# A state-space scan on four engines: two more products on GpSimd, half of B's masked copies on ScalarE, rows of C copied two places later

## The chip, the cores and the metric

The kernel runs on one core of one Trainium2 chip. The metric is the device time of one execution in microseconds; the lower the better. The times come from three runs on the chip, the profile from one more execution.

## What is computed

Two layers, each an attention-like block beside a mixture of experts, on 8 sequences of 256 tokens of 128 features. The change lies in the first layer's block, a selective state-space scan. Cut to what matters (256 inner channels, N = 16 states, one sequence is a batch):

```python
delta = softplus(pp[..., :D]);  Bm = pp[..., D:D + N];  Cm = pp[..., D + N:]
A_bar = exp(delta * A)
B_bar = (A_bar - 1.0) / dA * (delta * Bm)
U = X_main * B_bar
H = A_bar_t * H + U_t                  # over the 256 tokens
y_t = einsum('bn,bdn->bd', C_t, H)
Y = Y_ssm * silu(gate)
```

## The kernel before, in words

Five instruction queues are written out by hand (`@block.vector`, `.scalar`, `.gpsimd`, `.tensor`, `.sync`); each engine runs its own queue in order, and counting semaphores (`S[...]`) hold one engine for another. Nothing reorders the queues.

The scan stage runs over 8 batches. A batch has 16 steps; step s stands for the state pair n2 = s//2 (states 2·n2 and 2·n2+1, numbered r = 0, 1) and the half h = s%2 of the 256 channels, one per partition. In a step:

- ScalarE (`main`, line 1518) writes two exponentials `abar`, 128 x 256 each. There are eight buffers, so ScalarE may run up to eight steps ahead of VectorE's scans.
- TensorE (lines 1054, 1056) multiplies the transposed input `xT` with B's masked copies `bd`. For every state and token block, `bd` holds a matrix with B on the diagonal and -B beside it, so that the product gives differences of neighbouring tokens. It has two halves, c = 0 (128 x 129 per state) and c = 1 (128 x 128 used), one per block of 128 tokens. The products go to three rotating PSUM banks, so that the product of step s waits for the scan of step s - 3; in even batches steps 0 and 1 wait for one scan later (`par == 0`).
- VectorE (line 508) runs two scans over 256 tokens, and then, in `mult` for the step before (line 471), multiplies the scanned states in `zb` with C and a constant column, C read from PSUM. That PSUM row is made by TensorE (`c_rows`, line 1042), which broadcasts C over the partitions, one bank per state pair, two banks in turn.
- GpSimd can't read the C rows there, so for odd n2 ScalarE copies the row of r = 1 to SBUF (`scaled_row`, line 1501, one copy per half, into `crow`), and GpSimd makes that product (line 1789). VectorE makes the other six of eight in four pairs of state and half. `mult` waits for the copied row of its pair, since TensorE writes the bank again after it. `scaled_row` stands in ScalarE's queue at steps 5, 9, 13 and at step 1 of the next batch.
- GpSimd adds the two products (line 1792); TensorE sums the adds over the steps (line 1024), six steps later.

Beside this runs the preparation of the next batch: TensorE's `pro1` (lines 991, 994) after step 1, `pro2` (line 1002) after step 4 and `pro3` (line 1008) after step 8; ScalarE's `pro_a` (lines 1464 to 1471) at step 5 and `pro_b` (lines 1479 to 1484) at step 10, which splits C into three bfloat16 parts and waits for residues that GpSimd makes at its steps 3 and 5 (`pro_c`, `pro_m`; lines 1750 to 1761). ScalarE's `pro_c` (line 1490) and `down_a` (line 1508) copy PSUM results out at steps 0 and 2. GpSimd writes `bd` (`pro_bd`, line 1771), both halves of a state pair in two instructions. VectorE's `finish` (lines 480 to 485) stands at step 4 and completes the batch before. In batch 7 GpSimd has a gather by indirect DMA (line 1780) behind each of its last four adds.

Ahead of the stage VectorE completes `delta` (lines 427, 460) while GpSimd writes the first five state pairs of `bd`; ScalarE's first exponential waits for delta.

## Time and profile before

| | |
|---|---|
| median of 3 runs | 692.33 us (690.64 to 694.15) |
| the profiled execution | 693.44 us, its span 691.6 us |
| VectorE (DVE) busy over the span | 510.7 us, 74% |
| TensorE (PE) busy | 550.6 us, 80% |
| GpSimd (POOL) busy | 442.9 us, 64% |
| ScalarE (ACT) busy | 331.7 us, 48% |
| scans (line 508), first to last start | 119.6 to 371.2 us, 256 of them |

Shares of busy time are averages over stages with different limits: the scan stage is somewhat over a third of the span. A step of it is read from the timelines of its engines: which instruction started when, and what it had waited for.

### The profile page before, as it was taken

The numbers are of one execution on the slowest core, as the hardware profiler recorded it, in microseconds if no ns is written. First come the engines' busy times: TensorE is split into PE (matmuls) and PEld (weight loads), VectorE is DVE, ScalarE is ACT, GpSimd is POOL, SyncE is SP. The second block draws the span as 40 slices with busy tenths as digits, with TensorE's granted clock in tenths as the row PEclk, the third lists the DMA queues.
The fourth block names the chain that finished last, engine by engine and source line by source line (L and its number), as shares of the span: only waits on it lengthen the run. The fifth ranks groups of instructions, "written<-read, shape, count | busy, mean of one in ns | idle before, by whom it ended". The sixth has DMA issues, their size and how long they took to land.

```text
span 691.6 us, 12962 instructions
## 1 busy us (share of the span) xinstructions
PE 550.6 (80%) x3447; PEld 409.5 (59%) x3448; DVE 510.7 (74%) x1212; ACT 331.7 (48%) x802; POOL 442.9 (64%) x541
## 2 busy tenths in 40 slices
PE   3588975899899899989785889880476988999990
PEld 2433333767576667767563557560444768999990
DVE  7656589999899989999996642334777637666664
ACT  1733395866566646657530333320483543444430
POOL 3200059899999989999977687787027742545550
PEclk9999996999999999999987689995698989999996
DMA  7999100000000000000300433545941120222116
GB/s 237 180 296 281 38 2 0 1 1 1 1 1 0 0 0 1 0 0 0 121 1 18 119 87 123 170 143 194 358 173 43 49 66 26 55 63 57 52 27 182
DMA packets 55016, 54.81 MB, mean 79 GB/s; under 512 B 7743, under 2 KB 44182, under 8 KB 53952
## 3 DMA queue, kind: packets, MB, share of 16 engines
q1 hardware_dynamic: 49584, 42.57, 20.4%
q0 software_dynamic: 5392, 11.76, 6.4%
q8 instruction: 18, 0.29, 0.2%
q14 instruction: 22, 0.18, 0.1%
HBM read 34.24 MB, written 21.12 MB: 80 GB/s over the span
## 4 chain that ended last, share of the span: by engine, by line
PE 43%; DVE 23%; POOL 14%; issue 8%; ACT 7%; DMA 3%; DVEq 1%; SPq 1%; ACTq 0%; POOLq 0%
DVE arena L508 7%; PE bank L1368 6%; POOL expert_rows L1833 6%; PE bank L1355 6%; PE bank L1054 5%; PE bank L1056 4%; PE bank L1024 4%; POOL bd L1780 3%; PE bank L959 2%; DVE arena L471 2%; PE bank L994 2%; POOL arena L1792 2%; PE bank L1209 1%; DVE bn L310 1%; DVE hbuf L678 1%
## 5 line engine op out<-in xcount | busy, mean ns | idle before, releaser
L508 DVE TENSOR_TENSOR_SCAN arena<-bank,arena 128x256 f32<-128x256 f32 x256 | 160.9, 667 | 5.3 <-issue 5.3
L1518 ACT ACTIVATE arena<-delta,nega 128x256 f32<-128x256 f32 (+1 forms) x256 | 107.6, 499 | 7.6 <-DVE delta L460 5.7
L1792 POOL TENSOR_TENSOR arena<-arena 128x256 f32<-128x256 f32 x128 | 98.2, 771 | 19.1 <-DVE arena L471 14.0
L1054 PE MATMUL bank<-bd,xnw 128*128 128x258 f32 x256 | 84.6, 413 | 14.5 <-DVE arena L508 12.1
L1876 POOL DMA_INDIRECT pair_rows<-w1b,xnT x48 | 50.4, 1051 | 63.1 <-DVE w1b L769 55.4
L1024 PE MATMUL bank<-arena,ident 128*128 128x256 f32 x256 | 79.4, 394 | 9.0 <-POOL arena L1792 6.1
L471 DVE SCALAR_TENSOR_TENSOR arena<-arena,inva,bank 128x256 f32<-128x256 f32 x192 | 82.7, 457 | 0.0
L1771 POOL TENSOR_TENSOR bd<-cfs,btok 128x258 f32<-128x258 f32 x128 | 79.2, 640 | 0.0
L1056 PE MATMUL bank<-bd,xnw 128*128 128x256 f32 x256 | 78.0, 387 | 0.0
L1054 PEld LDWEIGHTS bank<-bd,xnw 128*128 128x128 f32 x256 | 44.1, 192 | 38.2 <-DVE arena L508 19.8
L1501 ACT ACTIVATE hbuf<-bank,inva 128x256 f32<-128x256 f32 x64 | 26.8, 469 | 74.7 <-PE bank L1042 74.5
L1368 PE MATMUL bank<-arena,hbuf 128*128 x384 | 54.7, 285 | 0.8 <-issue 0.3
L1024 PEld LDWEIGHTS bank<-arena,ident 128*128 128x128 f32 x256 | 43.9, 195 | 18.2 <-POOL arena L1792 10.1
L1056 PEld LDWEIGHTS bank<-bd,xnw 128*128 128x128 f32 x256 | 49.8, 195 | 7.6
L1355 PE MATMUL bank<-xsT,xm 128*128 128x128 f32 x384 | 51.1, 276 | 0.5 <-DVE b1s L752 0.5
L1789 POOL TENSOR_TENSOR arena<-arena,hbuf 128x256 f32<-128x256 f32 x64 | 49.3, 770 | 0.9 <-DVE arena L471 0.8
L1368 PEld LDWEIGHTS bank<-arena,hbuf 128*128 128x128 f32 x384 | 46.5, 191 | 3.6 <-issue 2.1
L1833 POOL DMA_INDIRECT expert_rows<-gate,zbuf x32 | 42.4, 1324 | 9.8 <-issue 9.8
L1355 PEld LDWEIGHTS bank<-xsT,xm 128*128 128x128 f32 x384 | 46.6, 192 | 1.0 <-DVE b1s L752 0.8
L1744 POOL COPY hbuf<-xm 128x512 f32<-128x512 f32 (+1 forms) x8 | 4.8, 612 | 60.0 <-ACT gate L1445 60.0
L751 DVE COPY xm<-bd 128x512 f32 x48 | 20.5, 427 | 30.7 <-issue 30.4
L906 PE MATMUL bank<-ident,xnw 128*128 128x128 f32 x32 | 7.8, 392 | 40.3 <-ACT xnw L1578 29.5
(284 smaller groups left out, 1111.7 us busy)
## 6 DMA issues: line engine op xcount, KB each, us to landing
expert_rows<-bd SPq DMA_DIRECT2D x8, 1024.0 KB, 9.8
xnT<-expert_rows SPq DMA_DIRECT2D x4, 1024.0 KB, 5.0
bd<-in_w SPq DMA_DIRECT2D x4, 1024.0 KB, 12.7
arena<-in_w SPq DMA_DIRECT2D x4, 1024.0 KB, 13.4
slots_in<-bd POOLq DMA_DIRECT2D x1, 3120.0 KB, 24.0
xnT<-slots_in SPq DMA_DIRECT2D x48, 65.0 KB, 1.8
xnw<-expert_rows SPq DMA_DIRECT2D x3, 1024.0 KB, 6.5
bd<-in_w SPq DMA_DIRECT2D x8, 256.0 KB, 4.4
```

The costliest lines, as they stand in the source:

```text
L471: m = V.scalar_tensor_tensor(out=zb[:, s % 8, r, :], in0=zb[:, s % 8, r, :], scalar=inva[:, h, n:n + 1], in1=c_bank(n2)[:, r * L:(r + 1) * ...
L508: m = V.tensor_tensor_scan(zb[:, s % 8, r, :], dw_bank(par, s)[:, r * L:(r + 1) * L], abar[:, s % 8, r, :], 0.0, ALU.add, ALU.mult)
L1024: pe.matmul(Y[:, h * L:(h + 1) * L], ident[:, :], zb[:, s % 8, 0, :], start=(s == 0), stop=(s == 15), skip_group_check=True).then_inc(S["p ...
L1054: pe.matmul(o[:, :, 0:P + 1], xT[:, par, 0, h * P:(h + 1) * P], bd[:, par, 0, 2 * n2:2 * n2 + 2, :], start=True, stop=False, skip_group_ch ...
L1056: pe.matmul(o[:, :, P:L], xT[:, par, 1, h * P:(h + 1) * P], bd[:, par, 1, 2 * n2:2 * n2 + 2, 0:P], start=False, stop=True, skip_group_chec ...
L1355: m = pe.matmul(bank[2 * (u % 2) + c // 2][:, c % 2 * P:(c % 2 + 1) * P], w1s[:, u % 2, c * P:(c + 1) * P], xsT[:, u % 2, :], start=True, ...
L1368: m = pe.matmul(bank[6 + u % 2][:, 0:P], hT[:, u % 2, c * P:(c + 1) * P], w2r[:, bass.ds(e, 1), c, :], start=(c == 0), stop=(c == HC - 1))
L1518: m = nc.scalar.activation(abar[:, s % 8, r, :], delta[:, h, bass.ds(b * L, L)], ACT.Exp, scale=negs[:, h, n:n + 1])
L1771: m = nc.gpsimd.tensor_tensor(bd[:, par, c, n, :], bid[:, None, :].broadcast_to([P, 2, P + 1]), btok[:, par, c, n, None].broadcast_to([P, ...
L1792: nc.gpsimd.tensor_tensor(zb[:, s % 8, 0, :], zb[:, s % 8, 0, :], zb[:, s % 8, 1, :], ALU.add).then_inc(S["q_ready"], 1)
L1833: nc.gpsimd.indirect_dma_start(out=moe[e], out_offset=bass.IndirectOffsetOnAxis(ap=idx[:, 4 * e + q:4 * e + q + 1], axis=0), in_=ye[:, e % ...
L1876: nc.gpsimd.indirect_dma_start(out=yd, out_offset=bass.IndirectOffsetOnAxis(ap=xs[:, u, P:P + 1].bitcast(I32), axis=0), in_=ys[:, u % 4, : ...
```

## The change

GpSimd makes three products of eight, VectorE five: a table `by_pool` gives GpSimd r = 1 of pairs 1 and 5 and both products of pairs 3 and 7. ScalarE copies six rows per batch instead of four, into four buffers in turn, and does so two steps later in its queue (7, 11, 15 and 3 of the next batch). It also writes the second half of `bd` (`half_bd`), as 128 x 128 copies with a scale per partition, at steps 13 to 15 of the batch before and at steps 0, 1, 2, 4 and 6; `pro_b` moves from step 10 to step 12. GpSimd writes the first half only. TensorE waits for both halves. Two semaphores of other stages become one.

```diff
+        def by_pool(n2):
+            return () if n2 % 2 == 0 else (1,) if n2 % 4 == 1 else (0, 1)
...
             def mult(b, s):
...
-                dve.wait_ge(S["crow_ready"], b * 4 + (n2 + 1) // 2) if n2 or later(b, 1) else None
+                dve.wait_ge(S["crow_ready"], b * ROWS_B + row_of(n2)) if n2 or later(b, 1) else None
                 dve.wait_ge(S["ab_free"], b * 16 + (s + 9))
-                for r in range(1 if n2 % 2 else 2):
+                m = None
+                for r in range(2):
+                    if r in by_pool(n2):
+                        continue
...
-                m.then_inc(S["p_ready"], 1)
+                if m is None:
+                    dve.wait_ge(S["p_ready"], b * 16 + (s + 2))
+                    dve.sem_inc(S["p_ready"], 1)
+                else:
+                    m.then_inc(S["p_ready"], 1)
...
                         pe.wait_ge(S["bd_ready"], b * 8 + n2 + 1)
+                        pe.wait_ge(S["half_ready"], b * 8 + n2 + 1)
...
+            def scaled_row(b, par, n2):
+
+                act.wait_ge(S["cbc_ready"], b * 8 + n2 + 1)
+                for r in by_pool(n2):
+                    n, u = 2 * n2 + r, row_of(n2, r) - 4
+                    if u >= 0:
+                        act.wait_ge(S["q_ready"], b * 16 + (2 * taken_at[u] + 2))
+                    elif later(b, 1):
+                        act.wait_ge(S["q_ready"], b * 16 + (2 * taken_at[u + ROWS_B] + 2 - 16))
+                    for h in range(NH2):
+                        m = nc.scalar.activation(crow_at(par, n2, r)[:, h, :], c_bank(n2)[:, r * L:(r + 1) * L], ACT.Copy,
+                                                 scale=inva[:, h, n:n + 1])
+                    m.then_inc(S["crow_ready"], 1)
+
+            def half_bd(b, par, n2):
+
+                if n2 == 0:
+                    act.wait_ge(S["pro_bte"], b + 1)
+                    if not (isinstance(b, int) and b < 2):
+                        act.wait_ge(S["dw_ready"], b * 16 - 16)
+                for n in (2 * n2, 2 * n2 + 1):
+                    m = nc.scalar.activation(bd[:, par, 1, n, 0:P], bid[:, 0:P], ACT.Copy, scale=btok[:, par, 1, n:n + 1])
+                m.then_inc(S["half_ready"], 1)
...
-                    if s in (5, 9, 13):
-                        scaled_row(b, (s - 5) // 4)
-                    if s == 1 and not (isinstance(b, int) and b == 0):
-                        scaled_row(b - 1, 3)
+                    if s in (7, 11, 15):
+                        scaled_row(b, par, (s - 5) // 2)
+                    if s == 3 and not (isinstance(b, int) and b == 0):
+                        scaled_row(b - 1, 1 - par, 7)
+                    if s in (0, 1, 2, 4, 6):
+                        half_bd(b, par, (0, 1, 2, 4, 6).index(s) + 3)
...
-                        if s == 10:
+                        if s == 12:
                             pro_b(b + 1, 1 - par)
+                        if s > 12:
+                            half_bd(b + 1, 1 - par, s - 13)
...
+            for n2 in range(3):
+                half_bd(0, 0, n2)
             act.wait_ge(S["dve_link"], dve_at["delta"])
...
-                for c in range(2):
-                    m = nc.gpsimd.tensor_tensor(bd[:, par, c, n, :], bid[:, None, :].broadcast_to([P, 2, P + 1]),
-                                                btok[:, par, c, n, None].broadcast_to([P, 2, P + 1]), ALU.mult)
-                m.then_inc(S["bd_ready"], 1)
+                nc.gpsimd.tensor_tensor(bd[:, par, 0, n, :], bid[:, None, :].broadcast_to([P, 2, P + 1]),
+                                        btok[:, par, 0, n, None].broadcast_to([P, 2, P + 1]), ALU.mult).then_inc(S["bd_ready"], 1)
```

How it moves the queues, at two places. First ScalarE in batch 0, from the exponentials of step 4 (line 1518; 1553 in the changed kernel) on. L1501 (1526) copies a row of C, L1464 to L1471 (1483 to 1490) is `pro_a`, L1537 a half copy of B. Before:

```order
L1518 ACTIVATE arena<-delta,nega 128x256 [waits ab_free]
L1518 ACTIVATE arena<-delta,nega 128x256
L1518 ACTIVATE arena<-delta,nega 128x256 [waits ab_free]
L1518 ACTIVATE arena<-delta,nega 128x256
L1501 ACTIVATE hbuf<-bank,inva 128x256 [waits cbc_ready]
L1501 ACTIVATE hbuf<-bank,inva 128x256
L1464 ACTIVATE xnw<-bank 128x512 [waits pro_x]
L1465 ACTIVATE bcur<-bank,colv 16x256
```

and now:

```order
L1553 ACTIVATE arena<-delta,nega 128x256 [waits ab_free]
L1553 ACTIVATE arena<-delta,nega 128x256
L1537 ACTIVATE bd<-cfs,btok 128x128 x2
L1553 ACTIVATE arena<-delta,nega 128x256 [waits ab_free]
L1553 ACTIVATE arena<-delta,nega 128x256
L1483 ACTIVATE xnw<-bank 128x512 [waits pro_x]
L1484 ACTIVATE bcur<-bank,colv 16x256
L1486 ACTIVATE ccur<-bank,colv 16x256
L1490 ACTIVATE csp<-ccur 16x256 [waits ee]
L1553 ACTIVATE arena<-delta,nega 128x256 [waits pro_xe,ab_free]
L1553 ACTIVATE arena<-delta,nega 128x256
L1537 ACTIVATE bd<-cfs,btok 128x128 x2
```

The copied row of pair 1 stood behind the exponentials of step 5; now `pro_a`, two more steps of exponentials and half copies stand ahead of it, and steps 0, 1 and 2 have half copies too.

Second, VectorE at pair 3 of batch 0, from the product of step 5 on. SCALAR_TENSOR_TENSOR at L508 (526) is a scan, at L471 (485) a product. Before:

```order
L471 SCALAR_TENSOR_TENSOR arena<-arena,inva,bank 128x256
L508 SCALAR_TENSOR_TENSOR arena<-bank,arena 128x256 [waits p_free,dw_ready,ab_ready]
L508 SCALAR_TENSOR_TENSOR arena<-bank,arena 128x256
L471 SCALAR_TENSOR_TENSOR arena<-arena,inva,bank 128x256 [waits ab_free,crow_ready,cbc_ready]
L508 SCALAR_TENSOR_TENSOR arena<-bank,arena 128x256 [waits p_free,dw_ready,ab_ready]
L508 SCALAR_TENSOR_TENSOR arena<-bank,arena 128x256
L471 SCALAR_TENSOR_TENSOR arena<-arena,inva,bank 128x256 [waits ab_free,crow_ready,cbc_ready]
```

and now:

```order
L485 SCALAR_TENSOR_TENSOR arena<-arena,inva,bank 128x256
L526 SCALAR_TENSOR_TENSOR arena<-bank,arena 128x256 [waits p_free,dw_ready,ab_ready]
L526 SCALAR_TENSOR_TENSOR arena<-bank,arena 128x256
L526 SCALAR_TENSOR_TENSOR arena<-bank,arena 128x256 [waits p_ready,ab_free,cbc_ready,crow_ready,p_free,dw_ready,ab_ready]
L526 SCALAR_TENSOR_TENSOR arena<-bank,arena 128x256
```

The products of pair 3 are gone from between the scans, and the next scan carries the waits that they had, the one for the copied rows among them.

## Rows read from the trace of the kernel before

**Rows 1.** Busy time, scan stage: length, PE, PEld, DVE, ACT, POOL, granted clock, DMA.

```profile
111.00:372.00 261.00, 232.91 (x1080) 170.83 (x1079) 253.41 (x482) 154.56 (x385) 240.32 (x353) 0.97 0.03 9
```

**Rows 2.** Timeline of VectorE in batches 4 and 5: start, length, line, count, idleness before.

```profile
245.80 1.27 DVE L508 TENSOR_TENSOR_SCAN arena<-bank,arena 128x256 f32<-128x256 f32 x2 [1.39 <-issue]
...
248.93 0.46 DVE L471 SCALAR_TENSOR_TENSOR arena<-arena,inva,bank 128x256 f32<-128x256 f32 x1
...
255.65 1.26 DVE L508 TENSOR_TENSOR_SCAN arena<-bank,arena 128x256 f32<-128x256 f32 x2
...
257.60 1.25 DVE L508 TENSOR_TENSOR_SCAN arena<-bank,arena 128x256 f32<-128x256 f32 x2
...
259.15 1.26 DVE L508 TENSOR_TENSOR_SCAN arena<-bank,arena 128x256 f32<-128x256 f32 x2
...
276.65 1.25 DVE L508 TENSOR_TENSOR_SCAN arena<-bank,arena 128x256 f32<-128x256 f32 x2
...
279.77 0.45 DVE L471 SCALAR_TENSOR_TENSOR arena<-arena,inva,bank 128x256 f32<-128x256 f32 x1
```

**Rows 3.** Timeline of TensorE: the first product of step 1 in batches 4 and 5.

```profile
240.59 0.70 PE L1054 MATMUL bank<-bd,xnw 128*128 128x258 f32 x2 [0.38 <-DVE arena L508]
...
270.96 0.70 PE L1054 MATMUL bank<-bd,xnw 128*128 128x258 f32 x2 [0.38 <-DVE arena L508]
```

**Rows 4.** Waits in the scan stage: us in total, times, longest.

```profile
ACT hbuf L1501 <- PE bank L1042: 74.5, 28, 11.3
```

**Rows 5.** Groups of instructions in the scan stage, GpSimd: count, busy us, mean ns, idleness before.

```profile
L1771 POOL TENSOR_TENSOR bd<-cfs,btok 128x258 f32<-128x258 f32 x121 | 72.1, 616 | 0.0
...
L1789 POOL TENSOR_TENSOR arena<-arena,hbuf 128x256 f32<-128x256 f32 x62 | 47.8, 771 | 0.8 <-DVE arena L471 0.8
```

**Rows 6.** Groups of instructions over the whole span, ScalarE, shapes kept apart.

```profile
L1518 ACT ACTIVATE arena<-delta,nega 128x256 f32 x128 | 54.1, 499 | 1.1 <-ACT csp L1471 1.0
...
L1501 ACT ACTIVATE hbuf<-bank,inva 128x256 f32<-128x256 f32 x64 | 26.8, 469 | 74.7 <-PE bank L1042 74.5
...
L1490 ACT ACTIVATE hbuf<-bank 128x512 f32<-128x512 f32 x8 | 4.7, 583 | 0.0
...
L1578 ACT ACTIVATE xnw<-acc,bn 128x128 f32<-128x128 f32 x8 | 3.3, 478 | 0.0
...
L1422 ACT ACTIVATE ltri<-cfs 128x128 bf16<-128x128 f32 x1 | 0.3, 296 | 0.0
```

**Rows 7.** Timeline of ScalarE in batches 4 to 6: `pro_a`, exponentials, the last piece of C.

```profile
248.07 0.60 ACT L1464 ACTIVATE xnw<-bank 128x512 f32<-128x512 f32 x1
...
250.06 3.30 ACT L1518 ACTIVATE arena<-delta,nega 128x256 f32 x8 [0.26 <-ACT csp L1471]
...
259.58 0.41 ACT L1484 ACTIVATE csp<-cres 16x256 bf16<-16x256 f32 x1 [2.62 <-POOL cres L1761]
...
290.05 0.41 ACT L1484 ACTIVATE csp<-cres 16x256 bf16<-16x256 f32 x1 [2.66 <-POOL cres L1761]
...
322.37 0.41 ACT L1484 ACTIVATE csp<-cres 16x256 bf16<-16x256 f32 x1 [2.77 <-POOL cres L1761]
```

**Rows 8.** Timelines of VectorE, GpSimd and ScalarE at the start of the stage.

```profile
101.84 0.68 DVE L427 TENSOR_TENSOR delta<-delta,arena 128x512 f32<-128x512 f32 x1
...
110.52 7.90 DVE L460 TENSOR_TENSOR delta<-delta,arena 128x512 f32<-128x512 f32 x8
...
125.80 0.46 DVE L471 SCALAR_TENSOR_TENSOR arena<-arena,inva,bank 128x256 f32<-128x256 f32 x1
...
111.72 8.89 POOL L1771 TENSOR_TENSOR bd<-cfs,btok 128x258 f32<-128x258 f32 x10
...
118.56 4.90 ACT L1518 ACTIVATE arena<-delta,nega 128x256 f32<-128x256 f32 x12 [5.74 <-DVE delta L460]
```

**Rows 9.** Timelines of GpSimd and TensorE at the end of batch 7.

```profile
372.64 0.73 POOL L1789 TENSOR_TENSOR arena<-arena,hbuf 128x256 f32<-128x256 f32 x1
...
377.25 1.22 PE L1024 MATMUL bank<-arena,ident 128*128 128x256 f32 x2 [1.47 <-POOL arena L1792]
```

More of the change, by code:

```diff
@@ L289, in dw_bank, with row_of, crow_at @@
             return bank[(s + par) % 3]
+        def by_pool(n2):
+            return () if n2 % 2 == 0 else (1,) if n2 % 4 == 1 else (0, 1)
+        ROWS_B = sum(len(by_pool(n2)) for n2 in range(N // 2))
+        def row_of(n2, r=None):
+            return sum(len(by_pool(m)) for m in range(n2)) + (by_pool(n2).index(r) if r is not None else len(by_pool(n2)))
+        def crow_at(par, n2, r):
+            return crow[:, (row_of(n2, r) + ROWS_B * par) % 4, :, :]
         def c_bank(n2):
@@ L1493, in _ @@
             ymt = z2p[:, :, :].rearrange("p b l -> p (b l)")
-            def scaled_row(b, k):
-                act.wait_ge(S["cbc_ready"], b * 8 + 2 * k + 2)
-                if later(b, 1):
-                    act.wait_ge(S["q_ready"], b * 16 + 4 * k - 12)
-                for h in range(NH2):
-                    m = nc.scalar.activation(crow[:, k, h, :], c_bank(2 * k + 1)[:, L:2 * L], ACT.Copy,
-                                             scale=inva[:, h, 4 * k + 3:4 * k + 4])
-                m.then_inc(S["crow_ready"], 1)
+            taken_at = [n2 for n2 in range(N // 2) for r in by_pool(n2)]
+            def scaled_row(b, par, n2):
[18 more added lines that the diff above has]
+                m.then_inc(S["half_ready"], 1)
             def down_a(b, par):
@@ L1551, in _ @@
             main(7, 1, False)
-            scaled_row(7, 3)
+            scaled_row(7, 1, 7)
             down_a(6, 0)
@@ L1599, in _ @@
             m.then_inc(S["act_link"], 1)
-            act.wait_ge(S["vm_zero"], 1)
+            act.wait_ge(S["tables_ready"], 2)
             for b in range(NB):
@@ L1632, in ret_out @@
                 nc.scalar.activation(retT[:, bass.ds(b * L, L)], bank[6 + par][:, 0:L], ACT.Copy).then_inc(S["r_free"], 1)
-            act.wait_ge(S["parity_ready"], 1)
+            act.wait_ge(S["tables_ready"], 1)
             qk_out(0, 0)
@@ L1730, in _ @@
             link(nc.gpsimd.tensor_tensor(parity[:, :], colv[:, C_HEAD:C_HEAD + 4], colv[:, C_HEAD + 4:C_HEAD + 8], ALU.add))
-            nc.gpsimd.tensor_tensor(parity[:, 0:2], parity[:, 0:2], parity[:, 2:4], ALU.add).then_inc(S["parity_ready"], 1)
+            nc.gpsimd.tensor_tensor(parity[:, 0:2], parity[:, 0:2], parity[:, 2:4], ALU.add).then_inc(S["tables_ready"], 1)
             pool.wait_ge(S["norm_ready"], 4)
@@ L1787, in main @@
                     pool.wait_ge(S["p_ready"], b * 16 + s + 3)
-                    if s // 2 % 2:
-                        nc.gpsimd.tensor_tensor(zb[:, s % 8, 1, :], zb[:, s % 8, 1, :], crow[:, s // 4, s % 2, :], ALU.mult
+                    n2, h = s // 2, s % 2
+                    done = by_pool(n2)
+                    for r in done:
+                        nc.gpsimd.tensor_tensor(zb[:, s % 8, r, :], zb[:, s % 8, r, :], crow_at(par, n2, r)[:, h, :], ALU.mult
                                                 ).then_inc(S["z_ready"], 1)
-                        pool.wait_ge(S["z_ready"], b * 8 + 2 * (s // 4) + s % 2 + 1)
+                    if done:
+                        pool.wait_ge(S["z_ready"], b * (2 * ROWS_B) + (2 * row_of(n2) - (1 - h) * len(done)))
                     nc.gpsimd.tensor_tensor(zb[:, s % 8, 0, :], zb[:, s % 8, 0, :], zb[:, s % 8, 1, :], ALU.add
@@ L1845, in _ @@
             pool.wait_ge(S["added1"], 64 * (E0 // 2))
-            nc.gpsimd.memset(vmf, 0.0).then_inc(S["vm_zero"], 1)
+            nc.gpsimd.memset(vmf, 0.0).then_inc(S["tables_ready"], 1)
             pool.wait_ge(S["ld_late"], 22 * 16)
```

2 lines of the change are left out of this document (1 added, 1 removed).

## Prediction

> **What bounds the kernel now.** Read the busy time by stretch first [rows 1]. In the scan stage, 111 to 372 us, VectorE is busy 253.4 of 261.0 us, GpSimd 240.3, TensorE 232.9, ScalarE 154.6. The change touches this stage alone, so the question is what ends each step there. The timeline of VectorE gives the steps [rows 2]: a step with two products goes from 255.65 to 257.60, 1.95 us; one with a single product from 257.60 to 259.15, 1.55 us. The second product costs 0.40, and by the same price a step without any costs 1.15.
>
> VectorE isn't the bound everywhere. TensorE builds the next batch's transposed input and its B and C (`pro1`) in one piece, after step 1 of a batch. In an even batch the first matmul of step 1 waits for the last scan of the batch before; it starts at 240.59, and the scan of step 2 can start only at 245.80, after 1.39 us of idleness [rows 2, 3]. From that start to that scan TensorE needs 5.2 us. In an odd batch the same matmul waits for one scan earlier: it starts at 270.96, the scan of step 2 at 276.65 [rows 2, 3], 5.7 us later, so only 0.5 us are spare.
>
> ScalarE idles 74.5 us, all of it waiting for rows of C [rows 4]. That is room, but the change fills it twice: with work, and with a longer way from one wait to the next.
>
> **The change, part by part.** Sixteen steps per batch; step s holds state pair s//2, half s%2.
>
> *VectorE* loses both products of pairs 3 and 7 where it had one: four products of 24 per batch, 1.6 us at 0.40.
> - Pair 3 (steps 6, 7): 0.8 per batch, nothing in its way; TensorE's product for step 9 stands ready well ahead there.
> - Pair 7 (steps 14, 15) lies in front of `pro1`. Into an even batch it gives nothing: the last scan and `pro1`'s 5.2 us fix the scan of step 2, and VectorE waits longer than its 1.39. Into an odd batch it gives the spare 0.5.
> So VectorE and TensorE alone would save 1.3 into each of the four odd batches and 0.8 into each of the three even ones.
>
> *GpSimd* takes four products per batch at 0.77 (3.1 us) and drops eight of sixteen writes of B's copies at 0.62 (4.9 us): 1.8 lighter per batch [rows 5]. It keeps up; its adds reach TensorE several steps before they are due. The Trainium skill ("GPSIMD Engine Reference", section 4.1, Engine selection) says the opposite of this move: elementwise work belongs on VectorE, GpSimd being about twice as slow. The prices agree (0.77 against 0.40); the sum by that rule alone is the fourth rival.
>
> *ScalarE* gains four row copies and sixteen half copies of 128 columns per batch. An exponential takes 0.499 [rows 6], eight of them 3.30 us [rows 7], so 0.40 from start to start: neighbours overlap by 0.10. A row copy is 0.37 (0.469 less 0.10). A half copy isn't in the trace: 128 columns, scaled by a column. The nearest rows are 128 columns with no such operand, 0.296, and with two, 0.478 [rows 6]: 0.20 to 0.38 from start to start. I take 0.29, the middle. The exponentials lead there too: by those two rows an operand costs 0.09, so 512 columns at 0.583 against 256 at 0.469 less 0.09 make 0.8 ns a column, and 0.40 less 128 columns is 0.30. The Trainium skill ("ScalarE: Activation LUTs", section What ACT_TABLE_LOAD costs) prices such an instruction at 186 ns, 0.833 ns a column and 93 ns an operand, less 93 ns overlap: an estimate of 0.293, and the sum by it would be the same.
>
> Work per batch on ScalarE grows from 19 to about 26 of 31 us. That would fit. But there is a cycle. In `pro_b` it waits for GpSimd's residue of C (releases at 259.58, 290.05, 322.37 [rows 7]); GpSimd makes it after its fifth add, which waits for VectorE's product of step 5. From the release up to the copied row of pair 1 of the next batch ScalarE now has, in order: the last piece of C 0.41; 11 pairs of exponentials 8.8; eight pairs of half copies 4.64; eight row copies 2.96; `pro_c` 0.48 (0.583 less 0.10) [rows 6]; `down_a` 0.37, taken as a row copy; `pro_a` 1.99 (248.07 to 250.06 [rows 7]); and 0.1 of latency: 19.8 us. VectorE waits for that row before the product of step 2, and from that product to the next release it is 259.58 - 248.93 = 10.65 us in an even batch and 290.05 - 279.77 = 10.28 in an odd one [rows 2, 7]. So no batch goes round faster than 30.1 into an odd and 30.45 into an even one. Before, the distances are 30.47 and 32.32. Into an odd batch VectorE and TensorE would come down to 29.2; ScalarE holds them at 30.1, so 0.4 is saved, not 1.3. Into an even one 31.5 is above 30.45, and the 0.8 stands.
>
> *The start.* In batch 0 ScalarE has no lead: it begins at 118.56, when delta is done [rows 8]. Ahead of the row of pair 1 there are now eight pairs of exponentials (6.4), five pairs of half copies (2.9) and `pro_a` (1.99), then two row copies (0.84): done at 130.7. VectorE's product of step 2, which waits for it and has all scans queued behind it, began at 125.80 [rows 8]. It is 4.9 late. Something comes back: eight adds for delta took 7.90 beside ten of GpSimd's writes in 8.89 [rows 8], 0.99 each; such an add alone took 0.68 [rows 8]. With five writes GpSimd is done by 116.2, and some 2.3 adds gain 0.3 each: -0.7. Into batch 1 I take VectorE's full 1.3 off: while VectorE stands, GpSimd clears what it is behind, and so releases ScalarE earlier after VectorE's product. At worst it is the 0.4 of the other odd batches.
>
> *The end.* In batch 7 GpSimd puts a gather behind each of the last four steps and paces them: its product of step 14 starts at 372.64, and TensorE's last sum at 377.25 waits for it [rows 9]. Steps 14 and 15 each gain a product of 0.73: +1.5, and nothing covers it, for the rest of the layer stands behind this sum. Pair 3 of batch 7 still gives 0.8.
>
> *At no cost:* TensorE's new wait for ScalarE's half stands ahead of the matmuls, row copies and sums of a pair, but the first half of a batch is written about 2 us after the release, at some 261.4 by the trace's clock, and TensorE comes to it a step ahead of 270.96 [rows 3]. Without that lead, each microsecond late would stop TensorE's whole queue. `pro_a` two instructions earlier frees TensorE's `pro2` sooner, beside VectorE's work. The shared table semaphore moves nothing.
>
> **The sum:** +4.9 - 0.7 (start) - 1.3 (into batch 1) - 3 x 0.4 (other odd batches) - 3 x 0.8 (even ones) - 0.8 + 1.5 (batch 7) = 0.0, rounded. The profiled execution took 693.4 us (span 691.6), 1.1 above the median 692.33; from the median I forecast **692.4**.
>
> **The rivals.**
> 1. *A half copy costs as much as the row with two operands*, 0.38. The cycle is 1.4 longer: 31.5 into an odd batch, 1.0 more than before where 0.4 was saved; into an even one 31.9, saving 0.4; into batch 1 about nothing; the start 0.9 worse. +5.8 - 0.7 - 0.1 + 3.0 - 1.2 - 0.8 + 1.5 = +7.5: **700**. It decides from about 0.32 on, where an odd batch is no faster than before. For it: the only 128-column rows with column operands on SBUF data are the dear ones. Against: the exponential's price.
> 2. *A half copy costs 0.20.* Cycle 18.3, no brake: +4.0 - 0.7 - 4 x 1.3 - 2.4 - 0.8 + 1.5 = -3.6: **688.8**.
> 3. *Every product taken from VectorE counts*: neither `pro1` nor ScalarE takes any back; only start and end remain. +4.2 - 8 x 1.6 + 1.5 = -7.1: **685.2**. For it: VectorE's 97% in the stage. Against: the 1.39 us ahead of step 2.
> 4. *GpSimd becomes the bound* at the bursts of two products. Eight batches times 3.1 are 24.6 us; its idle time in the stage is 261.0 - 240.3 = 20.7; if the dropped writes lay where they hid anyway, 3.9 spill over: **696**. Against: the writes dropped stand in the same queue between the same adds.
> That the change doesn't reach the instructions is excluded by the order of the queues.
>
> **How the numbers follow.** A measurement here tells about 0.5% (3.5 us) from no change. Forecast 0.42 (own range 689.5 to 695.5), rival 1 0.22, rival 2 0.16, rival 3 0.16, rival 4 0.04. Faster by over 0.5% (below 688.9): rival 3, half of rival 2, a little of the forecast, 0.27. Slower (above 695.8): nearly all of rival 1, rival 4, some of the forecast: 0.28. Within: 0.45. The range reaches from rival 3 to rival 1, the price of a half copy being its widest unknown: 685 to 700.
>
> **What would show it.** Right: scan steps of about 1.15 without products; VectorE idle some 5 us once, near 126 us, waiting for ScalarE's row; again about 0.9 in each later odd batch ahead of the product of step 2; the idleness ahead of step 2 in even batches up from 1.39 to about 2.2; ScalarE's wait for rows of C down to a small part of 74.5; TensorE's last sum about 1.5 later after VectorE's last scan. Wrong: half copies far from 0.29 from start to start; no stop in batch 0; GpSimd named ahead of TensorE's sums in mid-stage; another stage's length changed by more than a microsecond.

## The result, and the profile after

The changed kernel took 695.42 us (median of 10 runs, 693.93 to 697.22) against 692.13 of the kernel before (10 runs): a ratio of 1.0051 with the interval [1.0035, 1.0066]. It is slower by about half a per cent, 3.0 us above the forecast, inside the range of 685 to 700 and by 0.1 us inside the forecast's own, 689.5 to 695.5. The profiled execution took 695.23 us, its span 693.4.

Busy time in the scan stage, columns as in [rows 1]:

```profile
111.00:376.00 265.00, 231.41 (x1079) 172.60 (x1078) 242.69 (x451) 202.35 (x545) 225.97 (x320) 0.96 0.03 9
```

VectorE lost 10.7 us of work and GpSimd 14.4 [rows 1], ScalarE gained 47.8, and the stage didn't get shorter. So no engine's sum of work sets it. Where the time went shows in the releases, ScalarE's last piece of C [rows 7]. Timeline of ScalarE after the change, the first release (batch 0's own), those in batches 3 to 5, and the last:

```profile
110.97 0.41 ACT L1503 ACTIVATE csp<-cres 16x256 bf16<-16x256 f32 x1 [1.87 <-POOL cres L1802]
...
230.49 0.41 ACT L1503 ACTIVATE csp<-cres 16x256 bf16<-16x256 f32 x1 [2.05 <-POOL cres L1802]
...
262.86 0.41 ACT L1503 ACTIVATE csp<-cres 16x256 bf16<-16x256 f32 x1 [2.05 <-POOL cres L1802]
...
293.31 0.41 ACT L1503 ACTIVATE csp<-cres 16x256 bf16<-16x256 f32 x1 [2.05 <-POOL cres L1802]
...
325.40 0.41 ACT L1503 ACTIVATE csp<-cres 16x256 bf16<-16x256 f32 x1 [2.13 <-POOL cres L1802]
```

From release to release, and from the last one to the last sum that VectorE's `finish` takes (378.58 us before, 381.65 after), one execution of each:

| stretch | before, us | after, us | change | forecast |
|---|---|---|---|---|
| first release to the one in batch 0 (start) | 22.79 | 26.54 | +3.75 | +4.2 |
| into batch 1 | 30.44 | 30.16 | -0.28 | -1.3 |
| into batches 3 and 5 | 30.48, 30.47 | 30.45, 30.45 | -0.03, -0.02 | -0.4 each |
| into batches 2, 4 and 6 | 31.78, 32.31, 32.32 | 32.37, 32.37, 32.09 | +0.59, +0.06, -0.23 | -0.8 each |
| into batch 7 and its end | 56.21 | 56.25 | +0.04 | +0.3 |
| sum | 266.80 | 270.68 | +3.9 | 0.0 |

The loss at the start came nearly as forecast; the gains in the middle did not come. The two executions also differ outside these stretches, by -0.8 us ahead of the first release (110.97 for 111.78) and -1.3 behind the last sum (311.7 for 313.0). What lies behind the last sum takes 309.9 to 314.5 us in the runs of this document, so that is no more than they scatter. Timeline of VectorE in batch 0, and around the entries of batch 4 (even) and batch 5 (odd), beside [rows 2, 8]:

```profile
109.70 7.49 DVE L471 TENSOR_TENSOR delta<-delta,arena 128x512 f32<-128x512 f32 x8
...
129.49 0.48 DVE L485 SCALAR_TENSOR_TENSOR arena<-arena,inva,bank 128x256 f32<-128x256 f32 x1 [4.67 <-issue]
...
243.59 2.43 DVE L526 TENSOR_TENSOR_SCAN arena<-bank,arena 128x256 f32<-128x256 f32 x4 [0.61 <-DVEq L489]
...
248.24 1.27 DVE L526 TENSOR_TENSOR_SCAN arena<-bank,arena 128x256 f32<-128x256 f32 x2 [1.45 <-issue]
...
250.19 1.26 DVE L526 TENSOR_TENSOR_SCAN arena<-bank,arena 128x256 f32<-128x256 f32 x2
252.49 0.48 DVE L485 SCALAR_TENSOR_TENSOR arena<-arena,inva,bank 128x256 f32<-128x256 f32 x1 [1.03 <-ACT hbuf L1526]
...
276.36 2.43 DVE L526 TENSOR_TENSOR_SCAN arena<-bank,arena 128x256 f32<-128x256 f32 x4 [1.01 <-ACT arena L1553]
...
279.48 1.26 DVE L526 TENSOR_TENSOR_SCAN arena<-bank,arena 128x256 f32<-128x256 f32 x2
...
282.93 0.48 DVE L485 SCALAR_TENSOR_TENSOR arena<-arena,inva,bank 128x256 f32<-128x256 f32 x1 [0.24 <-ACT hbuf L1526]
...
291.32 3.58 DVE L526 TENSOR_TENSOR_SCAN arena<-bank,arena 128x256 f32<-128x256 f32 x6
```

Two kinds of stop are new. At 129.49, 252.49 and, briefly, 282.93 VectorE waits for pair 1's copied row. At 243.59 and 276.36 it stands ahead of the scan of step 0, held by the rows of pair 7, whose products it no longer makes. Timeline of ScalarE with those rows, `pro_a`, and a half copy between two exponentials:

```profile
128.59 0.81 ACT L1526 ACTIVATE hbuf<-bank,inva 128x256 f32<-128x256 f32 x2
...
241.58 1.55 ACT L1526 ACTIVATE hbuf<-bank,inva 128x256 f32<-128x256 f32 x4
...
247.34 0.60 ACT L1483 ACTIVATE xnw<-bank 128x512 f32<-128x512 f32 x1 [2.03 <-PE bank L1012]
...
251.55 0.82 ACT L1526 ACTIVATE hbuf<-bank,inva 128x256 f32<-128x256 f32 x2
...
264.12 0.68 ACT L1537 ACTIVATE bd<-cfs,btok 128x128 f32<-128x128 f32 x2
264.70 0.89 ACT L1553 ACTIVATE arena<-delta,nega 128x256 f32 x2
...
273.96 1.54 ACT L1526 ACTIVATE hbuf<-bank,inva 128x256 f32<-128x256 f32 x4
...
281.99 0.81 ACT L1526 ACTIVATE hbuf<-bank,inva 128x256 f32<-128x256 f32 x2
```

The line at 247.34 is the one that the prediction overlooked: `pro_a` of the even batch waits 2.03 us for TensorE's `pro1`, and pair 1's row (251.55) stands behind it. Timeline of TensorE there, the first product of step 1 [rows 3] and `pro1`, whose last matmul ends at 247.08:

```profile
243.03 0.70 PE L1073 MATMUL bank<-bd,xnw 128*128 128x258 f32 x2 [0.38 <-DVE arena L526]
...
245.18 1.90 PE L1012 MATMUL bank<-hbuf,wll 128*16 128x256 f32 x8
```

At the end of batch 7, GpSimd's products of step 15 and TensorE's last sum [rows 9]:

```profile
378.06 1.41 POOL L1830 TENSOR_TENSOR arena<-arena,hbuf 128x256 f32<-128x256 f32 x2
```

```profile
380.32 1.22 PE L1042 MATMUL bank<-arena,ident 128*128 128x256 f32 x2 [2.14 <-POOL arena L1834]
```

### The profile page after: what moved, and what is told of

Its sections match the earlier page's. It is cut to its first block, busy times and chain, and to the rows that moved or that the text cites. A ratio compares the mean times of both kernels' runs of the same rounds, so it can differ in the third digit from the quotient of the medians.

```text
span 693.4 us, 13148 instructions
## 1 busy us (share of the span) xinstructions
PE 547.6 (79%) x3447; PEld 411.0 (59%) x3448; DVE 498.6 (72%) x1180; ACT 379.5 (55%) x962; POOL 427.2 (62%) x509
## 4 chain that ended last, share of the span: by engine, by line
PE 39%; DVE 17%; POOL 12%; issue 8%; ACT 4%; DMA 2%; DVEq 1%; SPq 0%; POOLq 0%; ACTq 0%
PE bank L1387 6%; DVE arena L526 6%; PE bank L1374 6%; POOL expert_rows L1875 6%; PE bank L1073 5%; PE bank L1042 4%; PE bank L1075 4%; POOL bd L1819 3%; DVE arena L485 3%; PE bank L1012 2%; PE bank L1228 1%; DVE hbuf L696 1%; PE bank L1060 1%; PE bank L1026 1%; ACT arena L1553 1%
## 5 line engine op out<-in xcount | busy, mean ns | idle before, releaser
L526 DVE TENSOR_TENSOR_SCAN arena<-bank,arena 128x256 f32<-128x256 f32 x256 | 159.2, 668 | 10.6 <-issue 5.9
L1553 ACT ACTIVATE arena<-delta,nega 128x256 f32<-128x256 f32 (+1 forms) x256 | 112.6, 502 | 9.3 <-DVE arena L526 3.9
L1834 POOL TENSOR_TENSOR arena<-arena 128x256 f32<-128x256 f32 x128 | 96.7, 760 | 27.4 <-DVE arena L485 15.0
L1830 POOL TENSOR_TENSOR arena<-arena,hbuf 128x256 f32<-128x256 f32 x96 | 71.8, 762 | 10.9 <-DVE arena L485 10.7
L485 DVE SCALAR_TENSOR_TENSOR arena<-arena,inva,bank 128x256 f32<-128x256 f32 x160 | 68.6, 460 | 8.4 <-issue 4.7
L1073 PEld LDWEIGHTS bank<-bd,xnw 128*128 128x128 f32 x256 | 45.7, 194 | 33.6 <-DVE arena L526 16.0
L1075 PEld LDWEIGHTS bank<-bd,xnw 128*128 128x128 f32 x256 | 50.1, 196 | 7.7
L1526 ACT ACTIVATE hbuf<-bank,inva 128x256 f32<-128x256 f32 x96 | 38.0, 467 | 27.1 <-PE bank L1060 27.1
L1875 POOL DMA_INDIRECT expert_rows<-gate,zbuf x32 | 41.0, 1282 | 9.8 <-issue 9.8
L1537 ACT ACTIVATE bd<-cfs,btok 128x128 f32<-128x128 f32 x128 | 43.6, 392 | 0.0
L1811 POOL TENSOR_TENSOR bd<-cfs,btok 128x258 f32<-128x258 f32 x64 | 41.7, 653 | 0.0
```

The source lines that it names most:

```text
L485: m = V.scalar_tensor_tensor(out=zb[:, s % 8, r, :], in0=zb[:, s % 8, r, :], scalar=inva[:, h, n:n + 1], in1=c_bank(n2)[:, r * L:(r + 1) * ...
L526: m = V.tensor_tensor_scan(zb[:, s % 8, r, :], dw_bank(par, s)[:, r * L:(r + 1) * L], abar[:, s % 8, r, :], 0.0, ALU.add, ALU.mult)
L1073: pe.matmul(o[:, :, 0:P + 1], xT[:, par, 0, h * P:(h + 1) * P], bd[:, par, 0, 2 * n2:2 * n2 + 2, :], start=True, stop=False, skip_group_ch ...
L1075: pe.matmul(o[:, :, P:L], xT[:, par, 1, h * P:(h + 1) * P], bd[:, par, 1, 2 * n2:2 * n2 + 2, 0:P], start=False, stop=True, skip_group_chec ...
L1553: m = nc.scalar.activation(abar[:, s % 8, r, :], delta[:, h, bass.ds(b * L, L)], ACT.Exp, scale=negs[:, h, n:n + 1])
L1830: nc.gpsimd.tensor_tensor(zb[:, s % 8, r, :], zb[:, s % 8, r, :], crow_at(par, n2, r)[:, h, :], ALU.mult).then_inc(S["z_ready"], 1)
```

## The experiments

All diffs are against the changed kernel unless the text says otherwise. Ratios are to the kernel before, timed on the same chip; "intervals" are those from release to release.

**Pair 1's row ahead of `pro_a`.**

```diff
-                    if s in (7, 11, 15):
-                        scaled_row(b, par, (s - 5) // 2)
+                    if s in (5, 11, 15):
+                        scaled_row(b, par, (s - 1) // 4 * 2 - 1 if s < 15 else 5)
```

> The change with only the copy of pair 1's row back at step 5, ahead of the input copy; pairs 3, 5 and 7 stay two places later. Theory A: that one copy carries nearly all of the cost, so it comes out like all four moved back: 685 to 688 us, the stop in batch 0 down to about 0.6 us, no wait for ScalarE's row ahead of the product of step 2 in later batches. Theory B: 694 to 696, as the change.

692.14 us, ratio 0.9988 [0.9971, 1.0004]: the whole loss against the kernel before is gone, but no gain comes, so it lies between the two theories. The stop ahead of the product of step 2 is gone in the even batches; the intervals are 29.19 into batch 1, 30.15 and 30.10 into odd ones, 31.92 into batches 2 and 4, where the change had 30.16, 30.45 and 32.37. What is left in the odd ones is the stop for pair 7's rows. Nothing is won at the start, which takes 26.64 (26.54 in the change). Timelines of VectorE at the start and at the place of 276.36 above, and of TensorE at the start (`pro2`, then the product of step 5):

```profile
126.71 0.48 DVE L485 SCALAR_TENSOR_TENSOR arena<-arena,inva,bank 128x256 f32<-128x256 f32 x1 [0.56 <-issue]
...
130.87 1.27 DVE L526 TENSOR_TENSOR_SCAN arena<-bank,arena 128x256 f32<-128x256 f32 x2 [2.12 <-ACT arena L1553]
...
275.63 2.43 DVE L526 TENSOR_TENSOR_SCAN arena<-bank,arena 128x256 f32<-128x256 f32 x4 [1.01 <-ACT arena L1553]
```

```profile
128.40 0.36 PE L1020 MATMUL bank<-ident,bcur 16*128 16x16 f32 x2 [4.08 <-ACT csp L1490]
128.69 1.23 PE L1073 MATMUL bank<-bd,xnw 128*128 128x258 f32 x2
129.71 1.06 PE L1075 MATMUL bank<-bd,xnw 128*128 128x256 f32 x2
```

The stop for the row shrinks from 4.67 to 0.56, but at the scan of step 5 a new one of 2.12 appears. The profile names the exponentials there; those of step 5 had ended by 126. What ends just before the scan is TensorE's product of that step, at 130.77. It stands behind `pro2`, which waits for `pro_a`, and the half copies of batch 0 stand ahead of `pro_a` as they do ahead of the row. The product is also slow, 2.08 us where it took 1.13 before: from 128.40 to 132.70 the granted clock is 0.50, the lower of its two levels (1.2 GHz), after TensorE had stood for 4.08 us.

**All rows at the old places.**

```diff
-                    if s in (7, 11, 15):
-                        scaled_row(b, par, (s - 5) // 2)
-                    if s == 3 and not (isinstance(b, int) and b == 0):
+                    if s in (5, 9, 13):
+                        scaled_row(b, par, (s - 3) // 2)
+                    if s == 1 and not (isinstance(b, int) and b == 0):
```

> The change with all four copies of rows of C at their old places in ScalarE's queue (steps 5, 9, 13, and 1 of the next batch). Theory A (the late place of pair 1's row is the cost: it stands behind the input copy, which waits for TensorE's block, and behind two more steps): in batch 0 that row is done at 117.3 + 4.8 + 2.3 + 0.84 = 125.3 against a product wanted at 124.8, so the stop of 4.7 us falls to 0.6; the stop of 1.0 in even batches goes, and ScalarE's cycle no longer holds the odd ones. In all 8 to 10.5 us off the change: 685 to 687 us, 1.0% below the kernel before. Theory B (ScalarE is full, wherever the rows stand: it has 202 us of work in the stage and now waits for TensorE's rows at the early places again, 50 us or more): no better than the change, 695 or above.

696.74 us, ratio 1.0057 [1.0037, 1.0076]: as slow as the change. With the added work on ScalarE, all rows early are no better. The start is 27.53, and into batches 3 and 5 the interval is 31.6 here; the even ones fell to 31.5 to 31.9. Timelines of VectorE, TensorE and ScalarE, batch 5:

```profile
280.44 1.27 DVE L526 TENSOR_TENSOR_SCAN arena<-bank,arena 128x256 f32<-128x256 f32 x2 [1.84 <-ACT arena L1553]
```

```profile
276.83 0.63 PE L1009 MATMUL bank<-ident,hbuf 128*128 128x128 f32 x4 [1.42 <-ACT z2p L1543]
```

```profile
272.82 1.53 ACT L1526 ACTIVATE hbuf<-bank,inva 128x256 f32<-128x256 f32 x4
...
276.21 0.47 ACT L1543 ACTIVATE z2p<-bank,colv 128x256 f32 x1
```

The profile names the exponentials for the stop at 280.44, but those of step 2 had ended before 276. The scan starts 0.09 after TensorE's product of its step, which stands behind `pro1`; and `pro1` waits 1.42 us for ScalarE's `down_a` (L1543), ahead of which pair 7's rows now stand in the queue.

**Batch 0's half copies ahead of delta.**

```diff
-                    if s in (0, 1, 2, 4, 6):
+                    if s in (0, 1, 2, 4, 6) and not (isinstance(b, int) and b == 0):
...
-            for n2 in range(3):
+            for n2 in range(8):
```

> The change with all eight pairs of half copies of batch 0 written ahead of the first exponential, where ScalarE idles 3.6 us for delta; ten instructions of 0.29 fit into it. Theory A and B both: pair 1's row is done 2.9 us sooner in batch 0, the stop of 4.7 falls to 1.8; later batches go round as in the change, the first one gaining up to 0.75 less. 692.5 to 693.5 us. If the stop in batch 0 is given back anyway by ScalarE's cycle in the batches after it: 695.

692.57 us, ratio 1.0000 [0.9985, 1.0015]: as expected. The start is 23.64 (26.54 in the change), and all other intervals are the change's within 0.04. So about three microseconds of the change's loss come from batch 0's half copies, which stand ahead of both pair 1's row and `pro_a`.

**One product of pair 7 of batch 7 back on VectorE.**

```diff
-                    if r in by_pool(n2):
+                    if r in by_pool(n2) and not (isinstance(b, int) and b == 7 and n2 == 7 and r == 0):
...
-                    done = by_pool(n2)
+                    done = (1,) if isinstance(b, int) and b == 7 and n2 == 7 else by_pool(n2)
...
```

> The change, but in batch 7 VectorE makes one of the two products of pair 7 again, as before. The forecast's term for the end: TensorE's last sum comes 1.5 us sooner after VectorE's last scan, 693.9 us. If the end is hidden by what follows: 695.4, no change.

694.59 us, ratio 1.0025 [1.0010, 1.0040]: between the two expected times, and its interval overlaps the change's, so the time doesn't decide. The trace does: VectorE's idleness ahead of the last sum falls from 6.81 to 4.66 us, the value before (4.65), and from the last release to that sum it is 54.74 for 56.25, 1.5 less.

**The old split of products.**

```diff
-            return () if n2 % 2 == 0 else (1,) if n2 % 4 == 1 else (0, 1)
+            return () if n2 % 2 == 0 else (1,)
```

> Each odd pair has one product on GpSimd again (two of eight); half copies on ScalarE and late rows stay. Theory A (the products of pairs 3 and 7 shorten only what lies between pair 1's row and the release of the next batch; pair 3's 0.8 us is given back at TensorE's block for the next batch in the even batches and kept in the odd ones; the end's 1.5 us goes): odd batches 4 x 0.8 longer, even ones 0 to 0.8 each, the end 1.5 less: 696 to 699.5 us. Rival B (no product that VectorE hands over counts, the path goes through ScalarE and TensorE in every batch): only the end's 1.5 comes back, 693.5 to 694.5.

701.31 us, ratio 1.0125 [1.0101, 1.0150]: rival B falls, and theory A's upper end is 1.8 too low. The intervals are 30.76, 33.16, 31.22 and 33.14, that is 0.6 to 0.8 longer than the change's in odd *and* even batches. VectorE's products count: of the 1.6 us per batch that it hands over, 0.8 shows everywhere. So the change's two parts cancel. The split gains about 5.9 us (701.31 to 695.42, in different series; 4.8 from the first release to the last sum), and the rest of the change loses that and 3 more.

**GpSimd writes both halves again** (and ScalarE's calls of `half_bd` are gone).

```diff
-                        pe.wait_ge(S["half_ready"], b * 8 + n2 + 1)
...
-                nc.gpsimd.tensor_tensor(bd[:, par, 0, n, :], bid[:, None, :].broadcast_to([P, 2, P + 1]),
-                                        btok[:, par, 0, n, None].broadcast_to([P, 2, P + 1]), ALU.mult).then_inc(S["bd_ready"], 1)
+                for c in range(2):
+                    m = nc.gpsimd.tensor_tensor(bd[:, par, c, n, :], bid[:, None, :].broadcast_to([P, 2, P + 1]),
+                                                btok[:, par, c, n, None].broadcast_to([P, 2, P + 1]), ALU.mult)
+                m.then_inc(S["bd_ready"], 1)
```

> GpSimd writes both halves of B's masked copies again; the three products of eight and the late rows of C stay. Theory A (GpSimd has no room for it): its busy time in the change is 28.0 us per batch, the eight longer writes add 8 x 0.63 = 5.1, so 33.1 against a batch of 31.4 on average: 1.7 us more for each of the seven batch ends, and up to 3.1 more if it goes on waiting as it does now: 705 to 717 us. Rival B (ScalarE's half copies are what ate the gain, 16 x 0.29 = 4.7 us of ScalarE per batch): without them pair 1's row comes up to 2.9 us earlier in each batch and the run ends at 685 to 692.

703.99 us, ratio 1.0150 [1.0126, 1.0173]: rival B's time falls, though with GpSimd in the way this run can't tell what the half copies cost; theory A's mechanism holds, 1 us under its range. From 170.12 on all five intervals lie between 33.03 and 33.23, odd and even alike, against the 33.1 us of GpSimd's work that theory A had estimated. Windows between two releases, columns as in [rows 1]; GpSimd, the last of the five busy columns, works 32.54 of 33.25 us:

```profile
203.15:236.40 33.25, 28.71 (x136) 21.41 (x135) 29.91 (x57) 21.04 (x54) 32.54 (x50) 1.00 0.00 0
```

So the half copies on ScalarE are what makes the third product possible.

**The kernel before, with late rows alone** (diff against it):

```diff
-                    if s in (5, 9, 13):
-                        scaled_row(b, (s - 5) // 4)
-                    if s == 1 and not (isinstance(b, int) and b == 0):
+                    if s in (7, 11, 15):
+                        scaled_row(b, (s - 7) // 4)
+                    if s == 3 and not (isinstance(b, int) and b == 0):
```

> The kernel before with one thing of the change alone: the three rows of C two places later in the order of ScalarE. Theory A (pair 1's row behind the next batch's evacuations costs by itself): 2.0 to 3.7 us at the start and 0.6 to 0.8 in each even batch's entry, so 695 to 698 us. Rival B (the row's place costs only because half copies stand ahead of it on ScalarE): within 1 us of the kernel before, 692 to 694.

717.21 us, ratio 1.0346 [1.0322, 1.0370]: both theories missed by some 20 us. The edit was not what it was meant to be: `pro_b` stayed at step 10, so that pair 3's row, now at step 11, stands behind ScalarE's wait for the release. Timelines of ScalarE and VectorE:

```profile
275.35 0.41 ACT L1484 ACTIVATE csp<-cres 16x256 bf16<-16x256 f32 x1 [4.83 <-POOL cres L1761]
...
276.60 0.82 ACT L1501 ACTIVATE hbuf<-bank,inva 128x256 f32<-128x256 f32 x2
```

```profile
277.54 0.48 DVE L471 SCALAR_TENSOR_TENSOR arena<-arena,inva,bank 128x256 f32<-128x256 f32 x1 [2.92 <-ACT hbuf L1501]
```

A row that VectorE needs, behind a wait for GpSimd, which waits for VectorE: every batch is 3 to 4 us longer.

**The kernel before, with rows and `pro_b` late** (diff against it, beyond the one above):

```diff
-                        if s == 10:
+                        if s == 12:
                             pro_b(b + 1, 1 - par)
```

> The kernel before with ScalarE's order of the change alone: rows of C two places later and pro_b two places later (step 12), so that the row of pair 3 stands ahead of pro_b again; no half copies, old split of products. Theory A (the row of pair 1 behind pro_a costs by itself, and the 25 us of the run with late rows alone came from the row of pair 3 behind pro_b): some 2 us at the start and 0.6 to 0.8 in each of three even batches, 0 in the odd ones: 695 to 698 us. Rival B (any later place of a row or of pro_b costs in every batch): over 702. Rival C (the places cost nothing without the half copies): 691 to 694.

695.19 us, ratio 1.0029 [1.0016, 1.0042]: theory A, at its lower end. The start is 24.59 (22.79 before), the intervals into batches 2, 4 and 6 are 0.28, 0.26 and 0.0 longer (expected 0.6 to 0.8), those into odd ones unchanged. ScalarE's order costs by itself, chiefly at the start. Of the 25 us of the run before it, 22 belonged to pair 3's row.

**Half copies that cost less.**

```diff
-                    m = nc.scalar.activation(bd[:, par, 1, n, 0:P], bid[:, 0:P], ACT.Copy, scale=btok[:, par, 1, n:n + 1])
+                    m = nc.scalar.activation(bd[:, par, 1, n, 0:P], bid[:, 0:P], ACT.Copy, scale=0.5)
```

> ScalarE's half copies multiply by the constant 0.5 in place of a column of B (that part of the computation is changed: half of B's masked copies hold 0.5), all else as in the change. The nearest row of a copy with no scale column took 0.19 to 0.20 us at a pitch, against 0.29. Theory A (ScalarE's order from the release to pair 1's row sets the odd batches, ten half copies stand in it): 10 x 0.09 = 0.9 less in each odd batch, 1.1 at the start, 0 in the even ones: 689.5 to 692 us. Rival B (ScalarE has slack, the rows of TensorE set when pair 1's row comes): within 1 us of the change, 694.5 to 696. If the constant saves nothing in a copy, the pitch will show 0.29 and the run says nothing of either.

This kernel leaves B out of the second halves. 693.50 us, ratio 1.0011 [0.9996, 1.0027]: between the theories. The copy fell to 302 ns, from start to start 0.20. The start gained 0.8, but the intervals only 0.05 to 0.2, in odd and even batches alike, not 0.9 in the odd. There `pro_a` now waits for `pro1` too. Timeline of ScalarE, batch 5:

```profile
276.87 0.60 ACT L1483 ACTIVATE xnw<-bank 128x512 f32<-128x512 f32 x1 [1.40 <-PE bank L1012]
```

In the odd batches two chains of nearly the same length end in pair 1's row: ScalarE's own queue, and `pro1` with `pro_a` behind it. Shortening one leaves the other.

**VectorE's wait for rows that it doesn't use, on GpSimd.**

```diff
-                dve.wait_ge(S["crow_ready"], b * ROWS_B + row_of(n2)) if n2 or later(b, 1) else None
+                dve.wait_ge(S["crow_ready"], b * ROWS_B + row_of(n2)) if len(by_pool(n2)) == 1 else None
...
+                if n2 > 2 and n2 % 2:
+                    pe.wait_ge(S["crow_ready"], b * ROWS_B + row_of(n2 - 2))
+                if n2 == 1 and later(b, 1):
+                    pe.wait_ge(S["crow_ready"], b * ROWS_B)
...
+                    if done:
+                        pool.wait_ge(S["crow_ready"], b * ROWS_B + row_of(n2))
```

TensorE's wait keeps it from writing over a row not yet copied.

> The change with one thing alone: VectorE's wait for the rows of pairs 3 and 7, of which it uses none, stands on GpSimd (and TensorE's on writing over them); pair 1's row stays behind pro_a. Theory A (where pair 1's row is late, ScalarE's round sets the odd batches at 19.9 + 10.4 = 30.3 and TensorE's block with pro_a behind it the even ones, so the stop for pair 7's row is only waited out later, ahead of the product of step 2): releases stay 30.3 to 30.45 and 32.2 to 32.4 apart, 694.3 to 696 us. Rival B (the stop costs by itself, 0.65 in an odd batch and 0.4 in an even one as in the run with pair 1's row early): 691 to 692.5.

697.84 us, ratio 1.0074 [1.0049, 1.0099]: no gain, rival B falls, and the median is even 2 above theory A's range (its ratio's interval overlaps the change's). In the traced executions the way from the first release to the last sum is 0.7 longer than in the change, and what follows, which the edit doesn't touch, 2.7. The stop ahead of step 0 is gone, and the time is waited out at the next two places: in batch 4, 1.95 us for TensorE ahead of step 2 (1.45 in the change) and 1.02 for pair 1's row; in batch 5, 0.87 (none in the change) and 1.04 (0.24). The intervals are 30.11, 32.46, 30.52, 32.52, the change's less 0.05 to plus 0.15; the next, odd, is 31.26, and why was not followed.

The wait can't be dropped for pairs 1 and 5, where VectorE and ScalarE read the same PSUM bank. The Trainium skill ("PSUM — Partial Sum Buffer", section PSUM bank collisions raise a hardware error) says that two engines on one bank of a partition at the same time raise an error, reads against reads included; no run here tried it.

**Pair 1 wholly on GpSimd** (the edit above, and):

```diff
-            return () if n2 % 2 == 0 else (1,) if n2 % 4 == 1 else (0, 1)
+            return () if n2 % 2 == 0 else (0, 1) if n2 % 4 == 1 else (1,)
```

> The change with the split the other way round: GpSimd makes both products of pairs 1 and 5 and one of pairs 3 and 7, so VectorE needs no row of pairs 1 and 5, and its wait for those rows is GpSimd's. Theory A (what the change loses is VectorE's own stop for pair 1's row): the 3.7 at the start and the 1.0 in each even batch go, the end gives back 0.7 to 1.5: 686 to 690 us. Rival B (the round from ScalarE's row of pair 1 to the release of the next batch's C is as long by way of GpSimd, two more products of 0.77 in place of VectorE's steps): the odd batches stay at 30.4 and the even ones at 32: 692 to 695.

693.26 us, ratio 1.0021 [1.0002, 1.0039]: rival B by its time. VectorE's stops went elsewhere. The start, which theory A expected to shrink, takes 28.03, 1.5 more than in the change. Behind it VectorE waits 7.5 us in all for rows (3.8 in the change, not counting the stop in batch 0 nor those ahead of step 0), among them 0.94 at the row of pair 3 in each of two batches. ScalarE waits 23.0 us for GpSimd's residue of C (14.5 in the change). The first odd interval is 30.16, as expected, but the next is 31.56, and the first two even ones are 31.90 and 30.55. Why they shift was not followed.

**The stops taken away together:** pair 1's row at step 5, batch 0's half copies ahead of delta, batch 7's split, and the wait on GpSimd (the edits above together; VectorE keeps the wait for pair 7 of batch 7, where it makes a product).

> The change with pair 1's row at step 5, batch 0's half copies ahead of delta, one product of pair 7 of batch 7 on VectorE, and VectorE's wait for the rows of pairs 3 and 7, of which it uses none, moved to GpSimd. Theory A (these stops are separate and add up: 3.3 with pair 1's row, 0.8 at the end, some of the 2.9 of batch 0 that pair 1's row does not give already, 0.8 ahead of step 0 in three odd batches): 686 to 690 us. Rival B (with VectorE's stops gone ScalarE's exponentials are late by as much, for ScalarE is busy without a gap from the release on): 690.5 to 692.5.

684.80 us against 692.63 of the kernel before, ratio 0.9891 [0.9871, 0.9912]: theory A, and 1.2 us beyond its range; it beats both kernels. The start is 22.78 (as before the change), the intervals 29.19, 29.46 and 29.46 into odd and 31.58, 31.40 and 31.25 into even batches. Timeline of VectorE at the entries of batches 4 and 5, and the last sum:

```profile
242.04 1.27 DVE L526 TENSOR_TENSOR_SCAN arena<-bank,arena 128x256 f32<-128x256 f32 x2 [1.95 <-issue]
...
245.18 0.46 DVE L485 SCALAR_TENSOR_TENSOR arena<-arena,inva,bank 128x256 f32<-128x256 f32 x1
...
266.90 3.60 DVE L526 TENSOR_TENSOR_SCAN arena<-bank,arena 128x256 f32<-128x256 f32 x6
...
271.50 1.27 DVE L526 TENSOR_TENSOR_SCAN arena<-bank,arena 128x256 f32<-128x256 f32 x2 [0.23 <-issue]
...
370.73 0.69 DVE L501 TENSOR_TENSOR xnw<-bank,xnw 128x512 f32<-128x512 f32 x1 [4.65 <-PE bank L1042]
```

From batch 1 on no row of C stops VectorE any more (245.18 has no idleness ahead of it), and what is left at the entries is TensorE's `pro1`. In batches 1 to 6 this kernel differs from the one with pair 1's row at step 5 alone only by the wait on GpSimd. There that wait is worth about 0.65 into odd batches 3 and 5 (30.1 to 29.46) and 0.2 to 0.5 into the even ones (31.92, 31.92 and 31.46 to 31.58, 31.40 and 31.25). With pair 1's row late it was worth nothing.

## Why the prediction came out 3 us low

**Prices: right.** Three steps without products take 3.5 us (291.32), 1.17 each; 1.15 was forecast. The half copy, bounded by 0.20 and 0.38, is 0.29 from start to start (two from 264.12 to 264.70). None of the rivals' mechanisms came: the time lies nearest to rival 4's 696, but GpSimd doesn't set the middle of the stage.

**The start: right in kind and nearly in size**, +3.75 for +4.2. Pair 1's row ends at 129.40 and VectorE starts 0.09 later. The relief for delta's adds was over-sized: eight take 7.49 beside five writes of GpSimd, 7.90 beside ten [rows 8], so 0.4 and not 0.7. So the product of step 2 comes 4.50 later after the first release (18.52 for 14.02). From it to the release in batch 0 another 0.75 is won (8.02 for 8.77), with one write of GpSimd less in the way. The prediction had named this relief but put it into batch 1, so that 3.75 lies so near to 4.2 is in part luck.

**Even batches: here the step failed.** The prediction set the round through ScalarE at 30.45 by adding up its queue as if it never waited, found 31.5 above it, and concluded "the 0.8 stands". Up to the scan of step 2 that is right: it comes 17.75 us after the release (248.24 less 230.49), 18.53 before, 0.78 earlier. But that scan wasn't the last thing in the way. `pro_a`, in front of pair 1's row, needs `pro1`, the same block that holds the scan. From `pro1`'s end at 247.08 it is `pro_a`, two pairs of exponentials, a pair of half copies and the row, 252.37. VectorE, which was done with the scan of step 3 at 251.45, stops 1.03 us. The product of step 2 comes 22.00 after the release, 21.66 before. From it to the release 0.28 is won (10.37 for 10.65), and the sum is +0.06 where -0.8 stood. The run with pair 1's row ahead of `pro_a` shows it: the stop goes, and the interval falls from 32.37 to 31.92. The forecast's 31.5 comes (31.58 to 31.25) only when the wait for pair 7's rows ahead of step 0 is moved too.

**Odd batches: the mechanism right, the size off by a little that mattered.** The round was put at 19.8 + 10.28 = 30.1. It is 20.07 to the product (262.86 to 282.93) and 10.38 from there, 30.45. The 0.37 is all of the 0.4 that was to be saved. Into batch 1 the prediction took 1.3 and named 0.4 as the worst; 0.28 came. The forecast also saw the wait for pair 7's rows only as a wait that the next scan carries. It stops VectorE 1.0 us ahead of step 0 of an odd batch, and so only 0.24 of the 0.9 forecast is left ahead of the product of step 2 there. The rows themselves end only 0.15 after VectorE is done (275.50 for 275.35); the rest is what VectorE's queue has yet to do behind the wait. Alone this costs nothing (the run that moves it), since pair 1's row ends later anyway; once that row is early, it is what holds the odd batches at 30.1.

**The end: right**, +0.04 for +0.3. The last sum waits for GpSimd. It starts 6.92 after the end of VectorE's last scan, 5.44 before: the 1.5 forecast. From the last release to the end of that scan 1.44 is won (48.00 for 49.44), where 1.2 was forecast.

**GpSimd: right.** It isn't the bound in mid-stage, and would be with both halves of `bd` (the run with 33.03 to 33.23). The rule of the Trainium skill that the prediction weighed ("GPSIMD Engine Reference", section 4.1, Engine selection) says to leave elementwise work on VectorE. Here a product costs 0.76 us on GpSimd against 0.40, as the rule has it, and yet moving it gains, so the measurement decides: 0.8 us per batch between the old split and the new. The best version, 1.1% faster than the kernel before, keeps the new split. GpSimd had the time, and VectorE had not.

## What to carry to other kernels

When a step is put later in an in-order queue, look not only at how much work stands ahead of it but at the waits there: follow each to its releaser, and ask whether that releaser is the very block that already holds the consumer. A consumer should wait only for what it reads itself; a wait that it carries for another engine is hidden until the rest gets faster. Stops in a row hide one another, so take away one at a time to learn, and all together to gain. And where the profile names a releaser that had long been done, look for the engine whose work ends just before the start.
